# Conditioned two-layer transformer on eight cores: transposed scores as one 512-column product, hand-over by tile, and a new order around the attentions

**Profile.** How to read it: one execution, slowest core, us unless ns; L and a number is a source line. 1 busy time by engine, 2 the same in 40 slices (tenths; PEclk the granted TensorE clock), 3 DMA queues, 4 the chain that set the end, 5 groups by cost and what they waited for, 6 DMA issues and landing times.

```text
span 288.8 us, 5580 instructions; the slowest of 8 cores (286.2 to 288.8 us)
## 1 busy us (share of the span) xinstructions
PE 248.3 (86%) x2003; PEld 199.0 (69%) x2003; DVE 178.5 (62%) x387; ACT 150.8 (52%) x295; POOL 99.5 (34%) x87
## 2 busy tenths in 40 slices
PE   0338979799999998987999997689999998988895
PEld 0128866685665676767899986577777666878895
DVE  5155557976665887218584565987888874047351
ACT  6060742466775766663225173158888567570230
POOL 4300003969881932002202000969980001012120
PEclk9999999999999999999999999999999999999999
DMA  5975003233553103000000000046000000000101
GB/s 109 260 210 138 4 0 92 85 88 91 168 156 90 49 17 100 2 2 0 2 0 2 0 0 3 1 145 166 22 5 4 1 3 2 2 0 2 41 0 43
DMA packets 11594, 15.20 MB, mean 53 GB/s; under 512 B 3168, under 2 KB 8772, under 8 KB 11568
## 3 DMA queue, kind: packets, MB, share of 16 engines
q1 hardware_dynamic: 11568, 14.85, 18.8%
HBM read 14.12 MB, written 0.59 MB: 51 GB/s over the span
## 4 chain that ended last, share of the span: by engine, by line
PE 49%; issue 17%; DVE 12%; POOL 10%; DMA 5%; SPq 4%; ACT 3%; DVEq 0%; POOLq 0%; ACTq 0%
PE ps L580 15%; PE ps L769 6%; PE ps L704 5%; DVE mx L1064 5%; PE ps L723 5%; PE ps L686 4%; PE ps L623 4%; POOL w_fc L1202 3%; DMA probs<-L_cond_b_ada 3%; PE ps L665 3%; PE ps L581 2%; POOL w_stage L1198 2%; PE ps L666 2%; SPq L564 2%; PE ps L602 2%
## 5 line engine op out<-in xcount | busy, mean ns | idle before, releaser
L1064 DVE TENSOR_REDUCE mx<-ps 128x1 f32<-128x512 f32 x128 | 81.9, 684 | 20.4 <-PE ps L686 20.1
L892 ACT ACTIVATE probs<-ps 128x512 f32<-128x512 f32 x128 | 71.8, 598 | 37.1 <-PE ps L704 36.8
L704 PE MATMUL ps<-q_stack,k_stack 128*128 128x256 f32 x256 | 55.0, 304 | 2.4 <-DMA q_stack<-hid 2.4
L704 PEld LDWEIGHTS ps<-q_stack,k_stack 128*128 128x128 f32 x256 | 41.1, 189 | 17.6 <-issue 11.2
L686 PE MATMUL ps<-k_stack,q_stack 128*128 128x512 f32 x128 | 48.3, 403 | 0.0
L723 PE MATMUL ps<-probs,v_sb 128*32 128x256 f32 x512 | 34.3, 385 | 1.6 <-ACT probs L892 1.6
L580 PE MATMUL ps<-hpost,w_fc 128*128 128x256 f32 x216 | 31.8, 287 | 1.6 <-DVE hpost L1032 1.6
L580 PEld LDWEIGHTS ps<-hpost,w_fc 128*128 128x128 f32 x216 | 28.3, 190 | 4.6 <-DVE hpost L1032 3.0
L769 PE MATMUL ps<-w_fc,hid 128*128 128x288 f32 x216 | 30.4, 297 | 0.0
L1207 POOL TENSOR_TENSOR rstd<-veps,neghalf 128x2 f32<-128x2 f32 x8 | 5.6, 698 | 69.0 <-DVE veps L1009 69.0
L769 PEld LDWEIGHTS ps<-w_fc,hid 128*128 128x128 f32 x216 | 29.1, 188 | 0.0
(11 more groups left out here) (138 smaller groups left out, 399.8 us busy)
## 6 DMA issues: line engine op xcount, KB each, us to landing
w_stage<-L_cond_W_fc SPq DMA_DIRECT2D x4, 576.0 KB
w_stage<-L_cond_fc_w SPq DMA_DIRECT2D x4, 576.0 KB
uf<-L_cond_ada_w SPq DMA_DIRECT2D x3, 576.0 KB
probs<-L_cond_W_ada SPq DMA_DIRECT2D x2, 576.0 KB
q_stack<-hid SPq DMA_DIRECT2D x64, 2.0 KB
w_stage<-L_cond_W_qkv SPq DMA_DIRECT2D x2, 432.0 KB
residual<-x SPq DMA_DIRECT2D x2, 288.0 KB, 5.4
uf<-L_cond_W_ada SPq DMA_DIRECT2D x1, 576.0 KB
```

The source lines that it names most:

```text
L704: last = mm(ps[:, HALF * a:HALF * (a + 1)], k_stack[:, p, P * kt:P * (kt + 1)], q_stack[:, i, p, :], start=True, stop=True)
L892: fn(probs[:, n % 2, t % GROUP, :], ps[:, :], ACT.Exp, scale=SCALE).then_inc(free, 1)
L1064: v.tensor_reduce(mx[:, G % MX_RING, qt, 2 * pp + i:2 * pp + i + 1], ps[:, :], AX.X, ALU.max, negate=True).then_inc(free, 1)
```

**Timings so far.**

| | before |
|---|---|
| median of 3 runs | 290.43 us |
| profiled execution, its own time | 290.68 us |
| span of the profile (slowest core) | 288.8 us |
| spans of the eight cores | 286.2 to 288.8 us |
| TensorE busy | 248.3 us (86%) |
| VectorE busy | 178.5 us (62%) |
| ScalarE busy | 150.8 us (52%) |
| GpSimd busy | 99.5 us (34%) |
| granted TensorE clock, every core | 1.000 |
| first s1 / first s2 of layer 0 | 42.2 / 53.6 us |
| first s1 / first s2 of layer 1 | 178.6 / 187.9 us |

**Task.**

```python
# x (8, 512, 288), cond (8, 288); 16 heads of 18; FF = 1152; two layers
mod = silu(c) @ W_ada + b_ada                  # six vectors: shift, scale, gate, twice
h = layernorm(x) * (1 + scale) + shift
q, k, v = split(h @ W_qkv + b_qkv)             # layer 1: three matrices, no bias
att = softmax(q @ k.T / sqrt(18))              # 512 x 512 for each head
x = x + gate * (concat(att @ v) @ W_proj + b_proj)
h = layernorm(x) * (1 + scale2) + shift2
x = x + gate2 * (gelu(h @ W_fc1 + b_fc1) @ W_fc2 + b_fc2)
```

**Patch.** A transposed-score step used to multiply two key tiles by one head's 256 queries, two products into one bank. It now multiplies one key tile by the queries of both heads of a pair, one product of 512 columns; pv reads the probabilities in the new layout. The layer's opening has fewer stackings and one q/k unit less ahead of the first scores; these are placed at steps between the scores. Two more stackings go to ScalarE. Normalized tokens, the modulated halves and their high and low parts are handed over one tile at a time. Behind the attentions, the order of the early fc1 steps, of the gelu and of the weights' splits differs.

```diff
-SEL_BY_ACT = ((1, 0, 1, 0, 1, 1, 0, 1), (1, 0, 1, 1, 1, 1, 1, 1))
+SEL_BY_ACT = ((1, 0, 1, 1, 1, 1, 0, 1), (1, 1, 1, 1, 1, 1, 1, 1))
...
 def heads_steps(layer):
 
-    steps = [("qk", layer, 0, 2), ("qk", layer, 0, 0), ("tr", 0, layer, 1), ("qk_out", layer, 0, 2), ("mod", 0, layer, 1)]
-    steps += sel_steps(layer, 0, 2) + [("qk_out", layer, 0, 0), ("split", 0, layer, 1), ("qk", layer, 0, 1)]
-    steps += sel_steps(layer, 0, 0) + [("qk_out", layer, 0, 1), ("v", layer, 0), ("v_out", layer, 0)]
-    steps += [("qk", layer, 1, 2)] + sel_steps(layer, 0, 1) + [("qk_out", layer, 1, 2), ("v", layer, 1), ("v_out", layer, 1)]
-    return steps + sel_steps(layer, 1, 2)
+    steps = [("qk", layer, 0, 2), ("qk_out", layer, 0, 2), ("qk", layer, 0, 0), ("qk_out", layer, 0, 0), ("tr", 0, layer, 1)]
+    steps += [("mod", 0, layer, 1)] + sel_steps(layer, 0, 2) + [("split", 0, layer, 1), ("sel", layer, 0, 5), ("v", layer, 0)]
+    steps += [("v_out", layer, 0), ("qk", layer, 1, 2), ("qk_out", layer, 1, 2), ("v", layer, 1), ("v_out", layer, 1)]
+    return steps + [("sel", layer, 0, 6), ("sel", layer, 0, 7), ("sel", layer, 1, 0), ("sel", layer, 1, 1)]
 
 
 def first_half_rest(layer):
 
-    at = [(-7, ("qk", layer, 1, 1)), (-5, ("v", layer, 2)), (-4, ("v_out", layer, 2)), (-4, ("qk_out", layer, 1, 1)),
-          (1, ("sel", layer, 1, 4)), (2, ("v", layer, 3)), (3, ("v_out", layer, 3)),
+    at = [(-13, ("qk", layer, 0, 1)), (-12, ("sel", layer, 1, 2)), (-11, ("qk_out", layer, 0, 1)),
+          (-7, ("qk", layer, 1, 1)), (-7, ("v", layer, 2)), (-5, ("v_out", layer, 2)), (-5, ("qk_out", layer, 1, 1)),
+          (-4, ("sel", layer, 0, 3)), (-3, ("sel", layer, 0, 4)), (-2, ("sel", layer, 1, 4)),
+          (1, ("v", layer, 3)), (2, ("v_out", layer, 3)),
           (4, ("qk", layer, 1, 0)), (5, ("qk_out", layer, 1, 0))]
     return at + [(PER_GROUP * g + PER_GROUP + 1, ("sel", layer, 1, e)) for g, e in enumerate((5, 6, 7, 3))]
...
     for u in range(EARLY_FC1):
-        at += [(19 + 2 * u, ("fc1", layer, 0, u)), (20 + 2 * u, ("fc1_out", layer, 0, u))]
+
+        at += [(19 + 2 * u + u // 2, ("fc1", layer, 0, u)), (20 + 2 * u + u // 2, ("fc1_out", layer, 0, u))]
     end = NS - EARLY_AT
-    at += [(end, ("gelu", layer, c)) for c in range(2)]
-    at += [(end + 3, ("fc1", layer, 0, 3)), (end + 3, ("fc1_out", layer, 0, 3)), (end + 4, ("hsplit", layer, 0, 0))]
+    at += [(end + 1, ("gelu", layer, c)) for c in range(2)]
+    at += [(end + 2, ("fc1", layer, 0, 4)), (end + 4, ("fc1_out", layer, 0, 4)), (end + 4, ("fc1", layer, 0, 3)),
+           (end + 5, ("fc1_out", layer, 0, 3)), (end + 5, ("hsplit", layer, 0, 0))]
     return [(EARLY_AT + t, step) for t, step in at]
...
-    steps = [("fc1", layer, 0, 4), ("fc1_out", layer, 0, 4)]
-    steps += [("tro", layer, 1), ("hsplit", layer, 0, 1), ("tro_hi", layer, 1), ("tro_lo", layer, 1)]
+    steps = [("tro", layer, 1), ("hsplit", layer, 0, 1), ("tro_hi", layer, 1), ("tro_lo", layer, 1)]
     steps += fc2(0, 0) + [("proj", layer, 2), ("hsplit", layer, 0, 2), ("proj", layer, 3), ("x1", layer, 2)]
     steps += [("stats", 1, layer, 2), ("x1", layer, 3), ("stats", 1, layer, 3), ("aggr", 1, layer, 1)]
     steps += fc2(1, 0) + fc2(0, 1) + fc2(1, 1) + [("ln", 1, layer, 1), ("tr", 1, layer, 1)] + fc2(0, 2) + fc2(1, 2)
...
-    [(-8, ("w_split", 0, W_PROJ)), (-7, ("w_split", 0, W_PROJ_TAIL)), (-3, ("w_load", 0, W_FC1_1)), (-2, ("w_split", 0, W_FC1_0)),
+    [(-6, ("w_split", 0, W_PROJ)), (-6, ("w_split", 0, W_PROJ_TAIL)), (3, ("w_load", 0, W_FC1_1)), (-1, ("w_split", 0, W_FC1_0)),
      (4, ("w_split", 0, W_FC1_1)), (5, ("w_load", 0, W_FC1_TAIL)), (5, ("w_load", 0, W_FC2_0)),
      (8, ("w_split", 0, W_FC1_TAIL)), (12, ("w_split", 0, W_FC2_0)), (13, ("w_load", 0, W_FC2_1)), (13, ("w_load", 0, W_FC2_2)),
      (20, ("w_split", 0, W_FC2_1)), (21, ("w_load", 1, W_QKV0)), (26, ("w_split", 0, W_FC2_2)),
...
-    [(-14, ("ada_row", 0, 1)), (-13, ("ada_t", 0, 1)), (-12, ("ada_gate", 0, 2)), (-11, ("ada_gate", 0, 5)),
-     (-11, ("b2_gate", 0)), (-10, ("ada_load", 1, 0)), (12, ("ada_row", 1, 0)), (13, ("ada_t", 1, 0)), (13, ("ada_load", 1, 1)),
+    [(-10, ("ada_row", 0, 1)), (-9, ("ada_t", 0, 1)), (-8, ("ada_gate", 0, 2)), (-7, ("ada_gate", 0, 5)),
+     (-7, ("b2_gate", 0)), (-2, ("ada_load", 1, 0)), (12, ("ada_row", 1, 0)), (13, ("ada_t", 1, 0)), (13, ("ada_load", 1, 1)),
      (20, ("ada_row", 1, 1)), (21, ("ada_gate", 1, 2)), (22, ("ada_t", 1, 1)), (21, ("ada_load", 1, 2)), (28, ("ada_row", 1, 2)),
      (29, ("ada_gate", 1, 5)), (30, ("ada_t", 1, 2)), (14, ("ada_ln", 0)), (31, ("ada_ln", 1)), (31, ("b2_gate", 1))],
     [])
...
-            def transposes(src, main, tail):
+            def transposes(src, main, tail, ready, before):
 
                 ps, done = bank_to_fill(pe, *main)
-                for f in range(2):
-                    for i in range(HT):
+                for i in range(HT):
+                    pe.wait_ge(ready, before + i + 1)
+                    for f in range(2):
                         last = tr(ps[:, HALF * f + P * i:HALF * f + P * (i + 1)], src[:, i, P * f:P * (f + 1)], ident[:, :])
                 last.then_inc(done, 1)
                 ps, done = bank_to_fill(pe, *tail)
...
                 elif kind == "s2":
                     layer, t = args
-                    h, g, kk, j = t // 32, t // 8 % 4, t // 4 % 2, t % 4
-                    p, i = 2 * g + j // 2, j % 2
-                    if kk == 0 and i == 0:
+                    g, kk, pp, a = t // 8 % 4, t // 4 % 2, t // 2 % 2, t % 2
+                    p, kt = 2 * g + pp, 2 * kk + a
+                    if kk == 0 and a == 0:
                         G = group_no(layer, t // PER_GROUP)
                         pe.wait_ge(mx_in[2 * (G % MX_RING) + p % 2], 32 * (G // MX_RING + 1))
                     ps, done = bank_to_fill(pe, *step)
-                    for a in range(2):
-                        kt = 2 * kk + a
-                        last = mm(ps[:, HALF * a:HALF * (a + 1)], k_stack[:, p, P * kt:P * (kt + 1)],
-                                  q_stack[:, i, p, :], start=True, stop=True)
-                    last.then_inc(done, 1)
+                    mm(ps[:, :], k_stack[:, p, P * kt:P * (kt + 1)], q_stack[:, :, p, :], start=True, stop=True).then_inc(done, 1)
                 elif kind == "pv":
                     layer, n, a = args
                     g, kk = n // 2, n % 2
...
-                                  probs[:, n % 2, j, HALF * a:HALF * (a + 1)],
+                                  probs[:, n % 2, j // 2 * 2 + a, HALF * (j % 2):HALF * (j % 2 + 1)],
                                   start=(kk == 0 and a == 0), stop=(kk == 1 and a == 1))
                     if a:
                         last.then_inc(bank_done[bank] if kk else pv_half, 1)
...
-                    for f in range(2):
-                        last = fn(hf[:, f, :], ps[:, HALF * f:HALF * (f + 1)], ACT.Identity,
-                                  scale=mod_a[:, layer, n, f:f + 1], bias=mod_b[:, layer, n, f:f + 1])
-                    last.then_inc(free, 1)
+                    for f, done in enumerate((mod_done[n], free)):
+                        fn(hf[:, f, :], ps[:, HALF * f:HALF * (f + 1)], ACT.Identity,
+                           scale=mod_a[:, layer, n, f:f + 1], bias=mod_b[:, layer, n, f:f + 1]).then_inc(done, 1)
                     ps, free = bank_filled(act, "tr_tail", n, layer, h)
                     r = 3 * TAIL
                     fn(hf[0:r, 2, :], ps[0:r, 0:HALF], ACT.Identity,
...
-                last.then_inc(xn_ready[n], 1)
+                    last.then_inc(xn_ready[n], 1)
 
             for step in STEPS:
                 kind, args = step[0], step[1:]
...
-                    taken_out(dve, "tr_main", *args)
-                    taken_out(dve, "tr_tail", *args)
+                    dve.wait_ge(mod_done[n], H + 1)
                     if n == 0 and layer:
                         if h:
                             bank_filled(dve, "fc1", layer - 1, 1, PAIRS - 1)
                             for u in range(len(QK_UNITS)):
                                 bank_filled(dve, "qk", layer - 1, 0, u)
                     tile, whole, r = hact[1] if n else hact[h], hf, 3 * TAIL
-                    v.tensor_copy(tile[:, 0:2, :], whole[:, 0:2, :]).then_inc(hi_done[n], 1)
+                    for f in range(2):
+                        if f:
+                            taken_out(dve, "tr_main", *args)
+                        v.tensor_copy(tile[:, f, :], whole[:, f, :]).then_inc(hi_done[n], 1)
+                        dve.wait_ge(hi_done[n], 3 * H + f + 1)
+                        last = v.tensor_tensor(tile[:, 2 + f, :], whole[:, f, :], tile[:, f, :].bitcast(F32), ALU.subtract)
+                    last.then_inc(lo_done[n], 1)
+                    taken_out(dve, "tr_tail", *args)
                     v.tensor_copy(tile[0:r, 4, :], whole[0:r, 2, :]).then_inc(hi_done[n], 1)
```

(14 more changed lines are left out.)

**Predicted.** TensorE limits the attention, with VectorE nearly as full in the openings. Gains of 0.5 + 1.2 + 1.8 + 1.0 = 4.5 us, part given back to ScalarE queueing, make 290.4 - 4.0 = 286.4 us, between 282.5 and 290.4.

**After the run.** Change in run time: -3.3%.

The changed kernel takes 280.57 us (median of 4 runs, 280.41 to 281.09), the kernel before 290.08 us beside it: ratio 0.967, interval 0.965 to 0.969. That is 9.5 us less, where 4.0 were forecast.

A forecast was written before the change was run, and what follows sets the result against it.

The forecast's parts named there:

- 512-column transposed scores: Attention's transposed scores: streamed columns, not instruction count, set the pace, so one 512-column product buys little; 0.5 us counted.
- First scores ahead of the linear work: Layer openings: 26 products moved behind the first scores fill idle TensorE time; 1.2 us back in layer 0, 1.8 in layer 1.
- ScalarE's extra copies: ScalarE takes more stackings; new queueing there gives back part of the 4.5 us gain, leaving 4.0 us.
- Behind the attentions: After each attention, TensorE idled 3.68 of 39.20 us in layer 0; only hand-over by tile was priced, 1.0 us for both layers.
- Hand-over by tile: Normalized and modulated halves passed by tile shorten latencies: 0.6 us for a layer, 1.0 us for both with a slip elsewhere.
- The strongest counter-case: Openings: work between first scores delays row maxima and first transposed scores, the attention behind already full; 291.5 us, slower 0.11.

**Why the prediction was right in direction and wrong in size.**

**The main cause.** The same TensorE work is now laid out with far fewer waits. The two new orders, with the copies that belong to them, give 8.0 of the 9.5 us: with them alone the kernel took 282.4 us, against 280.6 us for the whole change and 290.4 us for the kernel before beside it. Putting back only the opening costs 4.2 us (284.8 us), putting back only the order behind the attentions costs 2.9 us (283.5 us). TensorE's busy time is 248.3 us before and 247.7 us after; its idle time between the first linear product and the last matmul fell from 19.8 to 11.7 us. Below, the path is that stretch, less what the first linear products lost by a slow clock that differs from core to core; it is 260.7 us before and 251.7 us after.

**Where the 5.5 us between forecast and result lie.** I forecast 4.0 us. The opening with its copies gave 4.2 us where I had 3.0 - 0.5 = 2.5; the order behind the attentions 2.9 us where I had nothing; the hand-over by tile about 0.5 us where I had 1.0; the 512-column form 0.5 us, as counted. That is 8.1 us, and 1.2 us more show only when the parts are together, in all 9.3 of the 9.5 us.

**512-column transposed scores: right, in mechanism and size.** I held that columns set the pace, and counted 0.5 us. With the old pairs of 256-column products put back the kernel took 280.9 us, 0.3 us more and within the uncertainty; the path was 0.5 us longer. The old pair costs 0.24 us and the new single product 0.23 to 0.24 us. The page "TensorE: Matmul & The Clock Gate" of the Trainium skill, section "Back-to-back issue gap", gives N / 2.4 + 2.5 ns for an isolated gap, an estimate of 216 ns for 512 columns, near these figures; its sustained figure of about 131 ns for 512 columns does not hold here, where pieces of the chain show 230 ns.

**First scores ahead of the linear work: the mechanism right, the size low.** I expected 3.0 us back (1.2 in layer 0, 1.8 in layer 1), because the moved q/k unit and stackings would fill TensorE's idle time beside the row-maximum reductions; with the opening put back the kernel took 4.2 us more. Idle time between the first scores and first transposed scores of layer 1 fell from 2.4 to 0.85 us, as the mechanism has it. Up to the first transposed scores the old opening idled 0.7 us more in layer 0 and 1.5 us more in layer 1, so there I had counted too much (my 2.84 idle us of layer 1's opening came from a stretch that ran 2.1 us into the attention; it was 2.42 us). What I did not count is that waits inside the attention go as well, for the second group of row maxima and their transfer: with the old opening each attention idled 0.7 us more (2.63 against 1.93 us, median of the cores).

**ScalarE's extra copies: the term with the wrong sign.** I took off 0.5 us for queueing on ScalarE. In the new order the opposite holds. With only these two stackings given back to VectorE the kernel took 283.7 us, 3.1 us more, since one of them is two copies (1.38 us) in the middle of the reductions that pace the opening. But in the old order the same division costs 4.2 us. The four combinations, all else as in the changed kernel:

| | two stackings on VectorE | on ScalarE |
|---|---|---|
| old opening | 284.8 us | 289.0 us |
| new opening | 283.7 us | 280.6 us |

So the order alone is worth 1.1 us, the copies alone cost 4.2 us, and both together give 4.2 us. In the old order ScalarE makes the two q copies (1.20 us) ahead of the copy of the k unit for which TensorE waits, which makes that wait 1.89 us instead of 1.16 us, and behind it TensorE's clock is lower for 3.4 us. Most of the 4.2 us is that clock: two cores had such a fall in layer 0 as well as in layer 1, set the device time, and took 1.8 us longer on the path than the six with one fall. At 1.8 us for a fall (an estimate from that difference) two falls are 3.6 us of the 4.3 us by which the path of these two cores grew. The page "PSUM — Partial Sum Buffer" of the Trainium skill, section "Engine vs sequencer instructions", calls ScalarE's queue strictly first in, first out; the trace agrees (the q copies begin at 171.22 us, the k copy behind them at 172.44 us). In the new order the q copies lie among the scores, and no wait for them is longer than 1.06 us.

**Behind the attentions: the step that failed most.** I gave all of it 1.0 us, and named only the hand-over by tile. With the order there put back, the kernel took 2.9 us longer, by the medians and on the path. I had seen 3.7 us of idle time in layer 0 and did not ask which waits it was made of. TensorE stood 0.78 us for the last probabilities before the last product with v, 0.88 us for the normalized output before its transposes, 0.57 us for the split output before the projection, and 0.82 us for the split tokens before fc1. The third early fc1 unit (1.7 us) now lies between the last transposed scores and the last product with v, and covers the first of them. Of the two later units the short one (7 products) now lies before the transposes of the attention's output and the long one (14) behind, where the kernel before had them the other way round, and the splitting of hid no longer stands ahead of the normalization on VectorE (1.23 us from those transposes to the normalization, now 0.42 us). The second wait is gone from the trace. With this order put back the waits were 0.8, 1.0 and 0.6 us, in both layers; which of the three moves gives how much, no run shows. I also left out that layer 1 has the same tail: 2.1 us of the saved idle time lie there, ahead of TensorE's last product.

**Hand-over by tile: the waits as counted, the gain half of it.** I counted 0.6 us for a layer. Put back alone it cost 0.4 us, within the uncertainty: 0.2 us on the path and 0.3 us ahead of it. From the second norm's row scale to the next fc1 it saved 6.17 - 5.52 = 0.65 us of latency, and TensorE idled 0.7 and 0.8 us less behind the two attentions. But in layer 0 the first linear product comes 0.3 us earlier and the first scores 0.4 us later after it, so nothing is won there; what holds them, no run shows.

**The strongest counter-case did not come.** I feared that linear work between the first scores would delay the row maxima, and named 291.5 us without adding it up from rows. The stretch from first scores to first transposed scores did grow (11.4 to 14.5 us and 9.3 to 11.4 us), but counted from the first linear product, slow pace taken off, the first scores of layer 0 came 3.7 us earlier (17.4 to 13.8 us), and the work in the stretch was work that used to stand before it.

What stays open: 1.2 us of the path's 9.0 us appear in none of the runs that put one part back, and no run puts back both orders and keeps the rest. And of the 1.8 us that the hand-over and the 512-column form give together by the medians, the traces show 1.0 us, and 0.5 us is a later start of the linear work in that run.

**What to carry to other kernels.**

Before pricing a reordering, list the waits of the engine that sets the pace, stretch by stretch, and ask of each whether independent work can be put in front of it; idle time near an attention's end is worth as much as in its middle, once for every layer. Count a copy by its instructions, not by its step, and look at which engine's queue it enters and what stands behind it there: the same two stackings were worth 3.1 us in one order and cost 4.2 us in the other, most of it by the clock. Compare runs from an event at which the clock is up again, because a slow start can differ by more than the effect sought. Put a change of order and its division of work back one at a time and together, because only the pair showed what each is worth.

**What the runs showed of the hardware.**

The clock of TensorE fell in the middle of a busy kernel. With the old opening and the new copies, TensorE waited 1.89 us once in layer 1's heads, after waits of 0.42 and 0.84 us, and within a microsecond of resuming its products of 256 columns started 0.21 us apart instead of 0.12 us; the granted clock of those windows was 0.50, that is 1.2 GHz, and on core 2 the slow stretch lasted from 175.0 to 178.5 us. All eight cores show it (mean clock 0.89 from 168 to 184 us). In layer 0 a wait of 1.83 us, the same on every core, was followed by such a fall on two of the eight cores only, 0 and 5; their heads took 21.5 us against 19.5 to 20.4 us on the others. With waits of 1.09 and 1.16 us at these places the clock stayed at 1.00, and so it did in the kernel before behind a wait of 1.68 to 1.70 us among layer 1's first scores. The fall costs 1.8 us (cores 0 and 5 against the other six), about half of its 3.4 us. The page "TensorE: Matmul & The Clock Gate" of the Trainium skill, section "HAM oscillation — how this bites in real kernels", describes the clock falling again in kernels whose TensorE waits between bursts; here one wait of under 2 us beside smaller ones was enough, and the same wait did it on some cores and not on others.

The start of the linear work was slow in every kernel. Behind a wait of 5.7 to 6.0 us the products of 256 columns started 0.21 us apart, the pace of the 0.50 stretches above, for 2.9 to 6.2 us, differently from core to core of one run; it cost 1.1 to 2.6 us. A printed clock of 1.00 does not show this, because the record of the clock begins only where the pace rises (25.7 us on core 2 of the kernel after). Taken off, the cores of the kernel before agree within 0.13 us, where they lay 0.8 us apart.
